# Output stage and routing of a Mamba-style block with a mixture of experts, as one pipeline

### Which function is being tuned?

```python
x = x + mixer(layernorm(x))          # x: 16 sequences x 256 tokens x 256, fp32
x = x + experts(layernorm(x))

# the end of mixer(): 512 channels, Y from the scan over tokens
Y = Y * silu(gate)                   # gate = layernorm(x) @ W_gate.T
return Y @ W_out.T

# the start of experts(): 8 experts, the best two of each token
logits = einsum('bsd,ed->bse', x, gate_w)
topw, sel = top_k(logits, 2)
topw = softmax(topw, axis=1)         # over the 256 tokens of a sequence
```

### What was edited?

One stage takes the place of two. In step s it projects block s-1, gates block s, computes the logits of block s-3 and transposes block s-2, in this order on TensorE. The gate has two banks and two SiLU tiles in place of four. Statistics, root and normalising are done per block. Blocks of x are kept in two buffers, the split normed tokens in two, the normed tokens before the transposes in one. The best two are taken in three parts (blocks 0-3, 4-5, 6-7). The experts' weights are loaded two per step, of them only two tiles are zeroed first, and they are split in steps 7 to 9. The loops are unrolled. The stage's allocations, the bodies of helpers that stay alike and most removed lines are left out below.

```diff
--- before.py
+++ after.py
+    def __init__(self, sc, name, items, padded=None):
+        self.padded = [label for label, _, _, _ in items if padded is None or label in padded]
+        for (label, _, _, _), raw in zip(self.items, self.raws):
+            if label in self.padded:
+                pool.memset(raw[:], 0.0).then_inc(self.zeroed, 1)
+    def load(self, sp, first=0, end=None):
+        for i, (label, _, _, loads) in list(enumerate(self.items))[first:end]:
+            if label in self.padded:
+                sp.wait_ge(self.zeroed, self.padded.index(label) + 1)
-def stage_mixer_out(nc, d, keep):
+def stage_back(nc, d, keep, expert_items):
...
+        out_w = Weights(sc, "wo", [("out", wo_h, wo_l, [((al, al, al), d["w_out"])])])
+        route_w = Weights(sc, "wr", [("route", wr_h, wr_l, [((al, al, slice(0, E)), d["w_route"])])])
+        expert_w = Weights(sc, "we", expert_items, ("bu", "bg"))
+        sg = [sc.sb(f"sg{k}", [P, BLK]) for k in range(2)]
+        x_sb = [sc.sb(f"x{k}", [P, TPB, DM]) for k in range(2)]
+        xn = sc.sb("xn", [P, TPB, DM])
+        lgT = sc.sb("lgT", [P, BLK])
...
+        PARTS = ((0, 4), (4, 6), (6, 8))
...
+        ps_g = [sc.bank(f"ps_g{k}") for k in range(2)]
+        ps_t = [sc.bank(f"ps_t{kt}") for kt in range(KT)]
+        ps_l, ps_lt = sc.bank("ps_l"), sc.bank("ps_lt")
+        LASTSTEP = NBLK + 3
...
         def _(sp):
+            load_y(0)
+            out_w.load(sp)
+            load_x(0)
+            sp.dma_start(ident[:], d["ident"]).then_inc(small_in, 16)
+            sp.dma_start(rank[:], d["rank"]).then_inc(small_in, 16)
+            route_w.load(sp)
+            for s in range(LASTSTEP + 1):
+                if live(s + 1):
+                    load_y(s + 1)
+                if s == 0:
+                    load_x(1)
+                if live(s - 2):
+                    m = s - 2
+                    sp.wait_ge(x_done, 2 * (m + 1))
+                    sp.dma_start(d["x1"][:, m * TPB:(m + 1) * TPB, :], x_sb[m % 2][:]).then_inc(x1_out[m % 2], 16)
+                    if live(s):
+                        load_x(s)
+                if live(s - 3):
+                    m = s - 3
+                    sp.wait_ge(hi_done, m + 1)
+                    sp.dma_start(d["x2h"][m], f32(x2h[m % 2][:])).then_inc(x2_out[m % 2], 16)
+                    sp.wait_ge(lo_done, m + 1)
+                    sp.dma_start(d["x2l"][m], f32(x2l[m % 2][:])).then_inc(x2_out[m % 2], 16)
+                if 2 <= s < 7:
+                    expert_w.load(sp, 2 * s - 4, 2 * s - 2)
...
         def _(pe):
+            def gate(n):
+                cols = slice(n * BLK, (n + 1) * BLK)
+                for ct in range(CT):
+                    at_least(pe, sg_done, CT * n + ct - 1)
...
+            def project_out(m):
+                if m == 0:
+                    pe.wait_ge(out_w.lo_done, 1)
+                pe.wait_ge(ul_done, CT * (m + 1))
...
+            def turn(m):
+                pe.wait_ge(xn_ready, m + 1)
+                at_least(pe, lo_done, m)
+                for kt in range(KT):
+                    for q in range(TPB):
+                        last = pe.transpose(ps_t[kt][:, q * P:(q + 1) * P], xn[:, q, kt * P:(kt + 1) * P], ident[:])
+                last.then_inc(tr_done, 1)
+            def logits(m):
+                if m == 0:
+                    pe.wait_ge(route_w.lo_done, 1)
+                pe.wait_ge(lo_done, m + 1)
+                at_least(pe, lT_done, m)
+                for kt in range(KT):
+                    last = three_passes(pe, ps_l[:], wr_h[:, kt, :], wr_l[:, kt, :], x2h[m % 2][:, kt, :],
+                                        x2l[m % 2][:, kt, :], kt == 0, kt == KT - 1)
+                last.then_inc(l_done, 1)
+            def turn_logits(m):
+                pe.wait_ge(lT_done, m + 1)
+                at_least(pe, lg_done, m)
...
+            def turn_part(p):
+                a, b = PARTS[p]
+                pe.wait_ge(sg_done, CT * NBLK)
+                at_least(pe, soft_exp, p)
+                pe.wait_ge(top_done, 2 * (p + 1))
...
+            for s in range(LASTSTEP):
+                if live(s - 1):
+                    project_out(s - 1)
+                if live(s):
+                    gate(s)
+                if live(s - 3):
+                    logits(s - 3)
+                if s == NBLK:
+                    turn_part(0)
+                if live(s - 3):
+                    turn_logits(s - 3)
+                if live(s - 2):
+                    turn(s - 2)
+            turn_part(1)
+            turn_part(2)
         def _(act):
+            out_w.split_hi(act)
+            route_w.split_hi(act)
+            def soften(p):
+                act.wait_ge(mx_done, p + 1)
+                act.activation(soft[p][:], ps_g[0][0:4 * (b - a), 0:SEQ], ACT.Exp, bias=mx[p],
+                               accum_out=tot[p]).then_inc(soft_exp, 1)
...
+            for s in range(LASTSTEP):
+                if live(s - 2):
+                    act.wait_ge(var_ready, s - 1)
+                    act.activation(rstd[s % 2][:], rstd[s % 2][:], ACT.Sqrt).then_inc(root_done, 1)
+                if live(s):
                     for ct in range(CT):
+                        act.wait_ge(g_done, CT * s + ct + 1)
+                        at_least(act, u_done, CT * s + ct - 1)
+                        act.activation(sg[ct % 2][:], ps_g[ct % 2][:], ACT.Silu).then_inc(sg_done, 1)
+                if live(s - 3):
+                    act.wait_ge(l_done, s - 2)
+                    at_least(act, lt_done, s - 3)
+                    act.activation(lgT[:], ps_l[:], ACT.Copy).then_inc(lT_done, 1)
+                if live(s):
+                    at_least(act, o_done, 2 * (s - 1))
                     for ct in range(CT):
+                        act.wait_ge(u_done, CT * s + ct + 1)
+                        act.activation(u_h[s % 2][:, ct, :], yb[s % 2][:, ct, :], ACT.Copy).then_inc(uh_done, 1)
+                if live(s - 2):
+                    m = s - 2
+                    act.wait_ge(tr_done, m + 1)
+                    at_least(act, l_done, m - 1)
+                    at_least(act, x2_out[m % 2], 32 * (m // 2))
+                    for kt in range(KT):
+                        last = act.activation(x2h[m % 2][:, kt, :], ps_t[kt][:], ACT.Copy)
+                    last.then_inc(hi_done, 1)
+                if s == NBLK - 1:
+                    expert_w.split_hi(act, 0, 4)
+                if s == NBLK:
+                    soften(0)
+                    expert_w.split_hi(act, 4, 6)
+                if s == NBLK + 1:
+                    expert_w.split_hi(act, 6, None)
+            soften(1)
+            soften(2)
         def _(pool):
+            out_w.zero(pool)
+            route_w.zero(pool)
+            expert_w.zero(pool)
+            for s in range(NBLK):
+                k = s % 2
+                pool.wait_ge(y_in[k], 128 * (s // 2 + 1))
+                for ct in range(CT):
+                    pool.wait_ge(sg_done, CT * s + ct + 1)
+                    pool.tensor_tensor(yb[k][:, ct, :], yb[k][:, ct, :], sg[ct % 2][:], ALU.mult
+                                       ).then_inc(u_done, 1)
+            expert_w.split_lo(pool)
         def _(v):
+            out_w.split_lo(v)
+            route_w.split_lo(v)
+            def low(s, ct):
+                v.wait_ge(uh_done, CT * s + ct + 1)
+                v.tensor_tensor(u_l[s % 2][:, ct, :], yb[s % 2][:, ct, :], f32(u_h[s % 2][:, ct, :]), ALU.subtract
+                                ).then_inc(ul_done, 1)
+            def normalise(m):
+                k = m % 2
+                v.wait_ge(root_done, m + 1)
+                v.reciprocal(rstd[k][:], rstd[k][:]).then_inc(rstd_done, 1)
+                v.wait_ge(rstd_done, m + 1)
...
+            def residual(m):
+                k = m % 2
+                v.wait_ge(x_in[k], 16 * (m // 2 + 1))
+                for b in range(2):
+                    v.wait_ge(o_done, 2 * m + b + 1)
+                    two = x_sb[k][:, 2 * b:2 * b + 2, :]
+                    v.tensor_tensor(two, ps_o[b][:].rearrange("p (q d) -> p q d", q=2), two, ALU.add).then_inc(x_done, 1)
...
+            def route(p):
+                a, b = PARTS[p]
+                on = slice(a * TPB, b * TPB)
...
+            for s in range(LASTSTEP):
+                if live(s - 3):
+                    v.wait_ge(hi_done, s - 2)
+                    for kt in range(KT):
+                        last = v.tensor_tensor(x2l[(s - 3) % 2][:, kt, :], ps_t[kt][:], f32(x2h[(s - 3) % 2][:, kt, :]),
+                                               ALU.subtract)
+                    last.then_inc(lo_done, 1)
+                if live(s - 2):
+                    normalise(s - 2)
+                if live(s - 1):
+                    residual(s - 1)
+                if live(s):
                     for ct in range(CT):
+                        low(s, ct)
+                if s == NBLK - 1:
+                    route(0)
```

(17 more changed lines are left out.)

### What does the profiler show before the change?

How to read it: one execution, slowest core, us unless ns; L and a number is a source line. 1 busy time by engine, 2 the same in 40 slices (tenths; PEclk the granted TensorE clock), 3 DMA queues, 4 the chain that set the end, 5 groups by cost and what they waited for, 6 DMA issues and landing times. The chain is left out here.

```text
span 2062.0 us, 33808 instructions
## 1 busy us (share of the span) xinstructions
PE 1905.9 (92%) x11718; PEld 1682.1 (82%) x11718; DVE 1521.6 (74%) x2468; ACT 1083.5 (53%) x1881; POOL 1228.2 (60%) x1730
## 2 busy tenths in 40 slices
PE   3773999999999999999999999999896599999997
PEld 3772888888888888888888888888795488888886
DVE  5995778778778778778778778777456387777775
ACT  3664556566566656656556556565433243333332
POOL 2553666666666666666666666665444176666664
PEclk9886999999999999999999999999997799999998
DMA  3335334333334233333343443440656411111210
GB/s 105 122 133 159 94 73 95 87 75 85 85 78 81 86 81 74 89 85 74 88 85 73 90 85 71 71 85 14 166 158 234 126 38 60 58 59 57 60 38 21
DMA packets 138565, 180.34 MB, mean 87 GB/s; under 512 B 43665, under 2 KB 83889, under 8 KB 138417
## 3 DMA queue, kind: packets, MB, share of 16 engines
q1 hardware_dynamic: 138416, 178.44, 35.0%
HBM read 135.64 MB, written 42.76 MB: 87 GB/s over the span
## 5 line engine op out<-in xcount | busy, mean ns | idle before, releaser
L604 POOL TENSOR_SCALAR mix_dec<-mix_cum,c_cumT 128x256 f32<-128x256 f32 (+1 forms) x1024 | 417.3, 428 | 397.3 <-DVE mix_ps_c L770 388.9
L644 PE MATMUL mix_ps_c<-mix_bc 128*128 128x128 f32 (+1 forms) x3072 | 547.9, 271 | 1.5 <-DVE mix_m_l L779 1.1
L762 DVE TENSOR_TENSOR mix_bc<-mix_ps_p,mix_bc 128x512 fp32r<-128x512 f32 x512 | 346.8, 687 | 191.3 <-ACT mix_bc L725 124.0
L644 PEld LDWEIGHTS mix_ps_c<-mix_bc 128*128 128x128 f32 x3072 | 459.6, 190 | 19.0 <-issue 3.2
L732 ACT ACTIVATE mix_m_h<-mix_ps_c 128x384 fp32r<-128x384 f32 x512 | 249.5, 492 | 412.2 <-DVE mix_ps_c L770 411.9
L73 PE MATMUL mix_ps_p<-m_xh,mix_w_h 128*128 128x512 f32 x1024 | 400.7, 391 | 14.6 <-DVE mix_w_l L739 10.7
L74 PE MATMUL mix_ps_p<-m_xl,mix_w_h 128*128 128x512 f32 x1024 | 400.8, 391 | 0.0
L75 PE MATMUL mix_ps_p<-m_xh,mix_w_l 128*128 128x512 f32 x1024 | 400.4, 391 | 0.0
L610 POOL TENSOR_TENSOR mix_dec<-mix_dec,mix_mask 128x512 f32<-128x512 f32 x256 | 332.2, 1298 | 21.3
L770 DVE TENSOR_TENSOR mix_ps_c<-mix_ps_c,mix_dec 128x384 f32<-128x384 f32 x512 | 283.9, 560 | 66.6 <-PE mix_ps_c L644 66.0
L779 DVE TENSOR_TENSOR mix_m_l<-mix_ps_c,mix_m_h 128x384 fp32r<-128x384 f32 x512 | 274.1, 549 | 22.4 <-ACT mix_m_h L732 4.7
(11 more groups left out here) (239 smaller groups left out, 3251.4 us busy)
## 6 DMA issues: line engine op xcount, KB each, us to landing
mix_cum<-cum_scratch SPq DMA_DIRECT2D x64, 1024.0 KB, 9.2
vT_scratch<-e_vs SPq DMA_DIRECT2D x16, 512.0 KB, 3.0
val_scratch<-e_vtok SPq DMA_DIRECT2D x16, 512.0 KB, 2.7
mix_w_raw<-w_bc SPq DMA_DIRECT2D x32, 256.0 KB, 4.4
mix_vst<-val_scratch SPq DMA_DIRECT2D x128, 64.0 KB, 6.9
mix_vT<-vT_scratch SPq DMA_DIRECT2D x64, 128.0 KB, 2.9
y_scratch<-mix_yst SPq DMA_DIRECT2D x64, 128.0 KB, 2.5
out_yb<-y_scratch SPq DMA_DIRECT2D x64, 128.0 KB, 2.9
```

The lines of the kernel that those rows point to most:

```text
L604: last = pool.tensor_scalar(dec[t % 3][:, s, c * SEQ:c * SEQ + w], cum[i % 3][:, j, s * SEQ + c * P:(s + 1) * SEQ], ncumT[:, tile, g * GH ...
L644: return pe.matmul(ps_c[:, s, c * SEQ:c * SEQ + SEQ - c * P], bc[t % 2][:, keys, 0, own], bc[t % 2][:, queries, 1, seen], start=c == 1 and ...
L762: v.tensor_tensor(bc[t % 2][:, 1, b, :], ps_p[(2 * t + b) % PB][:], f32(bc[t % 2][:, 0, b, :]), ALU.subtract).then_inc(bl_done, 1)
```

### How long did it take before?

| | us |
|---|---|
| median time of three runs | 2055.57 |
| the profiled execution's own time | 2063.75 |
| its span in the profile | 2062.0 |
| TensorE busy in the span | 1905.9 |
| first gate matmul of the output stage | 1452.47 |
| first output projection | 1470.76 |
| last residual sum of the output stage starts | 1549.86 |
| last op of the softmax weights starts | 1609.35 |
| first masked product of the experts' stage starts | 1626.93 |

### What was predicted before the run?

TensorE bounds the output steps, waits bound routing; the merge exposes a chain in each step. First projection to last softmax 146.4 us against 138.9, plus 3 at the start, less about 2 overlap: 2064 us, range 2048 to 2075.

### What happened to the run time?

The kernel now needs 1.5% more time.

The changed kernel takes 2088.61 us (median of four runs, 2085.61 to 2093.18), the kernel before 2056.32 us (2054.87 to 2059.99). The ratio is 1.0154, with a 95% interval of 1.0138 to 1.0169: 32.3 us slower.

A forecast was written before the change was run, and what follows sets the result against it.

The forecast's parts named there:

- the chain that sets a full step: From last gate matmul to next projection: router matmuls, logits' copy, high halves, last low half, 5.3 us; step 16.6 us.
- the end of the stage: After the seven steps: 5.8 us for the last projection, then an estimated 27 us for the last block.
- The first three steps: Start of the merged stage: 15.3 us each for the first two, without logits; a full step 16.6 us.
- the start: First projection about 3 us later, since ScalarE waits for the router's weights and the gate has two banks, not four.
- About 2 us of overlap was counted twice: Deduction from the summed loss of 10.5 us: about 2 us for overlaps counted twice.
- The reload of the masks stays at 17.2 us: From the last softmax to the experts' first masked product: 17.2 us, unchanged.
- the 8.5 us forecast: Net loss: 7.5 us from first projection to last softmax, plus 3 at the start, less about 2 for overlaps.
- The strongest way to the other side: Chain hides behind TensorE's routing work: step about 14.5 us, tail 20 us, time about 2045 us; no separate chance given.

The follow-up runs named there:

- The order alone: In the kernel before, the output stage's TensorE slot projects block s-1 before it gates block s, nothing else changed: 2116.5 us, ratio 1.0278 to the kernel before.
- all four edits: Kernel after with gate first, root after the SiLUs, router's weights split late, GpSimd's low halves of experts' weights left out: 2064.96 us, ratio 1.0035 to kernel before.

### Why was the prediction wrong?

The prediction said 2064 us (2048 to 2075), slower by about 8 us. The kernel became slower by 32.3 us, to 2088.6. The direction was right, and so was the chain that sets a full step. The step that failed most is the end of the stage: the forecast gave it 32.8 us, with the splits of the experts' weights as work of ScalarE alone, and it took 43.4 us, since GpSimd's half of these splits holds VectorE up in the best-two rounds. The first three steps, priced at the full clock, and the start were too cheap as well, by 5.9 and 3.3 us.

**The main cause.** In the new pipeline every step begins with an output projection whose operands come out of the gate just before it, by way of SiLU, product, high and low halves on three other engines. TensorE idles 19.0 us in the seven steps, against 0.04 before. Ahead of the first projection it idles 14.9 us, against 3.4, most of it (10.4 us) because the first SiLU, which has to free one of only two gate banks, stands behind weights that come late. Behind the last projection only 8.2 us of idle time came back, 5.3 up to the last softmax operation and 2.9 in the reload.

The runs bear this out. The order alone, put into the kernel before, made it 60 us slower (2116.5 us): TensorE waits 5 us per step there, 4.4 of them for this chain, and works at a lower clock. With the gate first in the new kernel and ScalarE's root behind the SiLUs, the time fell by 11.4 us, to 2077.2. The second cost is of the same size: with GpSimd's splits of the experts' weights left out the kernel took 2077.6 us, 11.0 us less. A third is small: with the split of the router's weights moved behind the first block the first projection came 3.8 us earlier. All of it together brought the kernel to 2064.96 us, 23.6 of the 32.3 us.

Point by point, what the forecast said and what came:

- *A full step takes 16.6 us.* It took 16.58. The chain from the end of the gate to the next projection was forecast at 5.3 us, and the trace shows it from 1589.5 to 1594.8: six router matmuls, the copy of the logits, four high halves, one low half.
- *The first two steps take 15.3 us, the third 16.6.* They took 17.70, 17.35 and 18.09, 5.9 us more in all. After a wait of 3.5 to 4.5 us TensorE ran part of these steps at its lower clock, 1.2 in place of 2.4 GHz (granted 0.88 to 0.91 in the mean, 1.00 from the fourth step on). The third step so has 15.88 us of TensorE work, where the same instructions take 14.38 in the fourth. The kernel before kept 1.00 in its steps, where it waited 0.04 us in all, and the forecast priced all matmuls at the full clock.
- *The last block needs 5.8 us for its projection and 27 for the rest.* From the start of the last projection to the end of the last softmax operation it took 43.4 us, 10.6 more. This is the largest miss. The forecast named the weight splits as an item in ScalarE's order and put the other half, on GpSimd, at nothing. Without that half this part is 8.4 us shorter; the other 2 us have no run of their own. The Trainium skill, SBUF — State Buffer, section "Who interferes with whom", says that a VectorE instruction with two SBUF inputs, or in a two-port mode, and a GpSimd instruction that reads SBUF exclude each other, that the one which issues first keeps the other waiting to its end, and that on this chip a reduction never takes part. The trace agrees: the 0.3 us multiply-add took 3.58 us and the 0.2 us copy 2.43 us, both to the end of a split, and the reduction between them 0.29 us.
- *The first projection starts 3 us later.* Measured from the first gate it is 6.3 us later (24.6 against 18.3). ScalarE waits for the router's weights as forecast, 2.7 us with their split. But Y is now loaded ahead of the output weights, and ScalarE's first split starts 10.1 us after the first gate in place of 6.3. The two gate banks, which the forecast names too, don't show here: from the first SiLU to the first projection it is 9.5 us, and 9.6 before.
- *About 2 us of overlap was counted twice.* Nothing of it showed.
- *The reload of the masks stays at 17.2 us.* It fell by 2.8 us, in favour of the change. No run shows why.
- These terms make the 8.5 us forecast into the 27.4 measured from the first gate to the first masked product: 8.5 + 5.9 + 10.6 + 3.3 + 2 - 2.8 = 27.5. The other 5 us of the 32.3 aren't shown to be the change's. Outside this stretch the profiled executions of the two kernels take 1887.5 us before and 1885.2 after, and those of all eight kernels of this case 1880.7 to 1887.5. The profiled execution of the kernel before took 2063.75 us, 7.4 above its median, so that the two profiles lie only 25 us apart. What makes the part outside longer or shorter stays open.
- *The strongest way to the other side: the chain hides behind routing work, a step takes 14.5 us.* It half does: of the 5.3 us TensorE works 3.1. That work isn't lost, it was moved. The 2.2 us left in each full step, and the 4.4 and 3.5 us of the first two, which have no logits, are TensorE's idle time.

My first explanation after the result fell as well. It said that gating each block ahead of the projection would empty the waits and save 23 us. It saved 8.5, because the wait moved to the SiLU, behind two loads of ScalarE's function tables and the root. The Trainium skill, ScalarE: Activation LUTs, section "What ACT_TABLE_LOAD costs", gives about 1283 ns for a load and 2.66 us for a switch with its drain. The trace agrees on the load, 1.28 us; here the whole switch takes 1.3 us, from the end of a copy at 1533.21 to the root at 1534.52, and the measurement decides.

What stays open: the last 8 us between the kernel with all four edits (2064.96) and the kernel before. Between the first gate and the first masked product the two profiles differ by 4.0 us. Its full steps still hold 1.35 us of waits each, and its end is 34.6 us long. No run took these apart.

### What carries over to other kernels?

Before merging two stages into one pipeline, write the ring of a step (which engine's output of this step does the first instruction of the next one need) and its length beside TensorE's work. If the first stage ran with TensorE full, each us of that ring which the moved work doesn't cover is lost in every step, while the idle time that one hopes to fill was paid once. An engine off the critical path isn't free work: a long GpSimd instruction can make a short VectorE instruction on SBUF tiles as long as itself (0.29 us became 3.58 here), and what waits for VectorE then waits too.

### What did the runs show of the hardware?

- A GpSimd split of 3.50 us stretched a VectorE operation from 0.29 to 3.58 us, and one of 2.94 us a copy from 0.18 to 2.43. Short operations of the per-block moments met the same in every step, 1.15 us in place of 0.17, beside GpSimd's products. These were off the path: VectorE still waited 1.9 us for the high halves behind them.
- With a wait of 5 us in each step of 18.7 us the granted clock was 0.83 in the mean over 130.9 us. In steps behind a wait of 3.5 to 4.5 us it was 0.88 to 0.91. Waits of 1.5 and 0.7 us in a step of 16.58 us left it at 1.00.
